# Recurrent layer with a residual sum: chunks of x of 4 steps instead of 8, loop bodies of 8 steps instead of 16

## The diff under test

Chunks have 4 steps and the bodies of all loops 8. There is one buffer of turned x and one scale of x in place of two. The maximum of a chunk is taken at its fourth predecessor's third step, and GpSimd reduces it after that step's sum. GpSimd's sum waits for the turned low half of h. SyncE's function chunk_dmas is as it was. At the start the first two chunks share one maximum, the sums of the weights are divided otherwise between ScalarE and VectorE, and fewer matmuls of zeros stand between the first products of h.

```diff
-CH = 8
-BODY = 2 * CH
-PB = 8
-PIECE = PB // 2
+CH = 4
+PB = 2 * CH
 AHEAD = PB - 1
-WARM_START = 4
+WARM_START = 6
...
-        x_turn = sb("x_turn", [P, 2, CH, M, B], F32)
+        x_turn = sb("x_turn", [P, CH, M, B], F32)
...
             def x_top_of(i, k):
                 if has_chunk(i, k):
-                    pool.wait_ge(x_max_ready, chunk_of(i, k) + 1)
+                    pool.wait_ge(x_max_ready, chunk_of(i, k) - 1)
                     pool.sem_inc(x_max_seen, 1)
                     top_of(x_top[:, :], x_max1[:, :], x_top_ready)
...
-                pool.wait_ge(h_ready, step_of(i, s) + 1)
+                if known(i) and step_of(i, s) == T - 1:
+                    pool.wait_ge(h_ready, T)
+                else:
+                    pool.wait_ge(hT_lo_ready, step_of(i, s) + 2)
                 pool.tensor_tensor(
...
-                if r == 1:
-                    x_top_of(i, k + 2)
+                if known(i) and step_of(i, s) == 0:
+                    x_top_of(0, 3)
+                if r == 2:
+                    x_top_of(i, k + 4)
...
+            def x_max_of(i, k):
+                if has_chunk(i, k):
+                    dve.wait_ge(x_raw_loaded[k % 2], 16 * J * (i + k // 2 + 1))
+                    nc.vector.tensor_reduce(x_max1[:, :], x_raw[:, k % 2, :, :].rearrange("p t c -> p (t c)"),
+                                            AX, ALU.max, apply_absolute_value=True).then_inc(x_max_ready, 1)
...
-                for d, q in due(LO_STEP, s, k):
-                    x_lo(i, k + d, q)
-                if r < 2:
-                    x_max_half(i, k + 2, r)
-                if r == 1:
-                    step_scales(i, k + 1)
-                if r in (3, 4):
-                    x_turn_half(i, k + 2, r - 3)
-                if r == 4:
-                    x_scales(i, k + 2)
+                if r == 0:
+                    x_turn_of(i, k + 3)
                 if r == 1:
-                    step_scales(i, k + 1)
+                    if not known(i) or chunk_of(i, k) > 0:
+                        step_scales(i, k + 1)
+                    x_scales(i, k + 3)
+                if r == 2:
+                    x_max_of(i, k + 4)
+                if r == 3:
+                    x_lo(i, k + 3)
...
-            for s in range(BODY):
+            for s in range(PB):
                 step(0, s)
-            with dve.Fori(1, LAST) as i:
-                for s in range(BODY):
+            with dve.Fori(1, LAST - 1) as i:
+                for s in range(PB):
                     step(i, s)
...
                     last = h_product(0, a, b, m, stop=(m, b) == (M - 1, LO))
-                    if (m, b) != (M - 1, LO):
+                    if (a, b) == (LO, HI) and m > 0:
                         warm_in(AHEAD, WARM_START)
```

More of the change, by code:

```diff
@@ L14 @@
 M = 4
-CH = 8
-BODY = 2 * CH
-PB = 8
-PIECE = PB // 2
-PIECES = CH // PIECE
+CH = 4
+PB = 2 * CH
 AHEAD = PB - 1
-HI_STEP = 10
-LO_STEP = 9
 PARTS = 2
-WARM_START = 4
+WARM_START = 6
 WARM_END = 10
 HI, LO = 0, 1
-MID = 7
+MID = 10
+W_MID = 14
 TOP = 14
@@ L45, in lstm_kernel @@
     MW = M // PARTS
-    HB = CH // 2
     NCH = T // CH
-    LAST = T // BODY - 1
+    LAST = T // PB - 1
     LOOPS = (T - AHEAD) // PB
-    assert B == Q and D == H and J == 4 and G == 4 and T % BODY == 0
+    assert B == Q and D == H and J == 4 and G == 4 and T % PB == 0
     x_units = x.rearrange("b (n t) (j c) -> n j b t c", t=CH, j=J)
@@ L72, in lstm_kernel @@
         bias_first = sb("bias_first", [P, GC], F32)
-        wx_max = sb("wx_max", [P, M + 2], F32)
+        wx_max = sb("wx_max", [P, 6], F32)
         wx_max1 = sb("wx_max1", [P, 1], F32)
@@ L91, in lstm_kernel @@
         x_floor = sb("x_floor", [P, 1], F32)
+        first_top = sb("first_top", [P, 1], F32)
         x_raw = sb("x_raw", [P, 2, CH, P], F32)
-        x_max = sb("x_max", [P, 2], F32)
+        x_max = sb("x_max", [P, 3], F32)
         x_max1 = sb("x_max1", [P, 1], F32)
@@ L97, in lstm_kernel @@
         x_exp = sb("x_exp", [P, 1], I32)
-        x_scale = sb("x_scale", [P, 2], I32)
-        x_turn = sb("x_turn", [P, 2, CH, M, B], F32)
+        x_scale = sb("x_scale", [P, 1], I32)
+        x_turn = sb("x_turn", [P, CH, M, B], F32)
         x_part = sb("x_part", [P, 2, PB, M, B], F16)
@@ L149, in lstm_kernel @@
         fixed = sem("fixed")
+        first_max_ready = sem("first_max_ready")
+        first_top_ready = sem("first_top_ready")
+        first_scale_ready = sem("first_scale_ready")
         x_max_ready = sem("x_max_ready")
@@ L179, in lstm_kernel @@
         known = lambda i: isinstance(i, int)
-        step_of = lambda i, s: BODY * i + s
+        step_of = lambda i, s: PB * i + s
         chunk_of = lambda i, k: 2 * i + k
@@ L195, in of_blocks @@
             return t.rearrange("p (a x) -> p x a", a=M)[:, :, MW * f:MW * f + MW]
-        def due(step, s, k):
-            return [(d, q) for d in range(3) for q in range(PIECES)
-                    if CH * (k + d) + PIECE * q - step == s]
         block = ctx.enter_context(nc.Block())
@@ L231, in _ @@
             load_x(0, 0)
+            load_x(0, 1)
             for m in range(M):
@@ L239, in _ @@
                 if m == 1:
-                    load_x(0, 1)
+                    sp.wait_ge(x_turned, 2)
+                    for k in range(2, 4):
+                        load_x(0, k)
                     for j in range(J):
@@ L245, in _ @@
             load_residual(0, 1)
-            for k in range(2, 4):
-                sp.wait_ge(x_turned, k - 1)
-                load_x(0, k)
             for k in range(2):
@@ L288, in _ @@
             top_of(spare[:, 1:2], spare[:, 0:1], spare_done)
-            x_top_of(0, 0)
+            pool.wait_ge(first_max_ready, 1)
+            top_of(first_top[:, :], x_max[:, 2:3], first_top_ready)
             pool.wait_ge(h0_max_ready, 1)
@@ L295, in _ @@
             top_of(wh_top[:, :], wh_max1[:, :], wh_top_ready)
-            x_top_of(0, 1)
+            x_top_of(0, 2)
             pool.sem_inc(out_ready, H_FREE)
-            for s in range(BODY):
+            for s in range(PB):
                 residual(0, s)
-            with pool.Fori(1, LAST) as i:
-                for s in range(BODY):
+            with pool.Fori(1, LAST - 1) as i:
+                for s in range(PB):
                     residual(i, s)
-            for s in range(BODY):
-                residual(LAST, s)
+            for n in (LAST - 1, LAST):
+                for s in range(PB):
+                    residual(n, s)
         @block.scalar
@@ L316, in weight_hi, with x_hi @@
                                    scale=f32v(scale[:, :])).then_inc(ready, 1)
-            def x_hi(i, k, q):
+            def x_hi(i, k):
                 if has_chunk(i, k):
                     n = chunk_of(i, k)
[L321 to L328, removed]
+                    if known(i) and n < 2:
+                        act.wait_ge(first_scale_ready, 1)
+                    else:
+                        act.wait_ge(x_scale_ready, n - 1)
+                        act.wait_ge(x_done, CH * n - CH)
+                    act.wait_ge(x_turned, n + 1)
+                    act.activation(x_part[:, HI, k % 2 * CH:k % 2 * CH + CH, :, :], x_turn[:, :, :, :], ACT.Copy,
+                                   scale=f32v(x_scale[:, :])).then_inc(x_hi_ready, 1)
             def seed(i, s):
@@ L333, in seed @@
                     if s % CH == 0:
-                        act.wait_ge(x_scale_ready, chunk_of(i, k) + 1)
-                        if known(i) and step_of(i, s) == CH:
+                        act.wait_ge(x_scale_ready, chunk_of(i, k) - 1)
+                        if known(i) and step_of(i, s) == PB:
                             act.wait_ge(bias_loaded, 16 * J)
@@ L361, in step @@
                 if known(i) and now == 0:
-                    x_hi(0, 1, 0)
-                for d, q in due(HI_STEP, s, k):
-                    x_hi(i, k + d, q)
+                    x_hi(0, 2)
+                if r == 2:
+                    x_hi(i, k + 3)
             act.sem_inc(seeded, PB)
@@ L368, in _ @@
             act.activation(spare[:, 2:3], spare[:, 0:1], ACT.Sigmoid)
[L369 to L372, removed]
+            for k in range(2):
+                x_hi(0, k)
+            for m, a in ((1, 0), (2, 0), (3, G * H // 2)):
+                act.wait_ge(wx_in[m], 16)
+                weight_sum(wx_raw, wh_part, m, a, G * H, wx_max[:, m:m + 1], wx_sums_ready)
             act.wait_ge(wx_scale_ready, 1)
@@ L375, in _ @@
                 weight_hi(wx_raw, wx_part, wx_scale, m, wx_hi_ready)
[L376 to L381, removed]
+            for m, a in ((1, 0), (2, 0), (3, G * H // 2)):
+                act.wait_ge(wh_in[m], 16)
+                weight_sum(wh_raw, wh_part, m, a, G * H, wh_max[:, m:m + 1], wh_sums_ready)
             act.wait_ge(wh_scale_ready, 1)
@@ L384, in _ @@
                 weight_hi(wh_raw, wh_part, wh_scale, m, wh_hi_ready)
-            for s in range(BODY):
+            for s in range(PB):
```

(159 more changed lines are left out.)

## The program it belongs to

```python
xW = einsum('ntd,dg->ntg', x, Wx) + b
def step(carry, xw_t):
    prev_h, prev_c = carry
    a = xw_t + prev_h @ Wh
    i, f, o = sigmoid(a[:, :H]), sigmoid(a[:, H:2*H]), sigmoid(a[:, 2*H:3*H])
    g = tanh(a[:, 3*H:])
    next_c = f * prev_c + i * g
    next_h = o * tanh(next_c)
    return (next_h, next_c), next_h
_, hs = scan(step, (h0, zeros), swapaxes(xW, 0, 1))      # 128 steps, one after the other
return x + swapaxes(hs, 0, 1)
```

## The kernel as it stood

| What | us |
|---|---|
| Median of 3 runs (lowest to highest) | 771.13 (768.13 to 771.74) |
| The profiled execution's own time | 769.05 |
| Span of the profiled execution | 767.2 |
| TensorE busy | 708.6 (92%) |
| VectorE busy | 511.8 (67%) |
| GpSimd busy | 74.2 (10%) |
| TensorE waits for the turned high half of h (line 522), 13 times | 19.5, longest 3.5 |
| TensorE waits for the turned low half of h (line 534), 13 times | 8.7, longest 1.4 |
| GpSimd idle ahead of the reduction x_top (line 263), put down to issue, 14 times | 103.3 |
| GpSimd idle ahead of the next sum (line 277), put down to issue, 14 times | 97.9 |
| A batch of 48 matmuls in an undisturbed step | 2.59 |
| VectorE's maximum over half a chunk of 8 steps (line 429) | 0.65 |
| GpSimd's sum of one step (line 277) | 0.52 |
| Raw x, from the issue of one transfer of 128 KB to its landing, median | 2.7 |

### One profiled run, no edit

How to read it: one execution, slowest core, us unless ns; L and a number is a source line. 1 busy time by engine, 2 the same in 40 slices (tenths; PEclk the granted TensorE clock), 3 DMA queues, 4 the chain that set the end, 5 groups by cost and what they waited for, 6 DMA issues and landing times.

```text
span 767.2 us, 30130 instructions
## 1 busy us (share of the span) xinstructions
PE 708.6 (92%) x12712; PEld 332.4 (43%) x12712; DVE 511.8 (67%) x1681; ACT 314.3 (41%) x834; POOL 74.2 (10%) x154
## 2 busy tenths in 40 slices
PE   1798999999998999999998999989999899999996
PEld 0354444444443444444443444434444344444442
DVE  7986767676765767557765676757676576756654
ACT  2753444444442443443433434424444344444332
POOL 0000111110010101001010010101110011101101
PEclk9999999999999999999998999999999899999999
DMA  8901120202012020301202012120302102020100
GB/s 340 252 4 28 30 56 25 57 1 63 20 27 56 27 55 0 81 2 27 55 27 56 0 31 52 27 56 8 75 0 54 30 0 55 0 56 0 28 17 15
DMA packets 54259, 34.44 MB, mean 45 GB/s; under 512 B 3392, under 2 KB 53184, under 8 KB 53184
## 3 DMA queue, kind: packets, MB, share of 16 engines
q1 hardware_dynamic: 54208, 33.90, 17.2%
HBM read 25.49 MB, written 8.39 MB: 44 GB/s over the span
## 4 chain that ended last, share of the span: by engine, by line
PE 50%; issue 27%; DVE 17%; ACT 3%; POOL 2%; DMA 0%; POOLq 0%; SPq 0%; DVEq 0%
PE gates L651 27%; PE gates L644 22%; DVE h_part L530 3%; DVE h_part L518 2%; ACT if_act L349 2%; DVE h L526 2%; DVE hT L522 1%; PE gates L685 1%; DVE fc L502 1%; ACT tc L358 1%; DVE x_max L429 1%; DVE ig L504 1%; DVE c L508 1%; POOL out_buf L277 1%; DVE wx_max L413 1%
## 5 line engine op out<-in xcount | busy, mean ns | idle before, releaser
L651 PE MATMUL gates<-wh_part,hT 128*32 128x512 f16 x6144 | 368.4, 387 | 29.2 <-DVE hT L522 19.5
L644 PE MATMUL gates<-wx_part,x_part 128*32 128x512 f16 x6144 | 356.6, 382 | 21.7 <-ACT wx_part L315 19.6
L651 PEld LDWEIGHTS gates<-wh_part,hT 128*32 128x32 f16 x6144 | 153.8, 98 | 221.3 <-DVE hT L522 57.5
L644 PEld LDWEIGHTS gates<-wx_part,x_part 128*32 128x32 f16 x6144 | 166.0, 98 | 193.0 <-issue 26.9
L349 ACT ACTIVATE if_act<-gates,unscale 128x256 f32<-128x256 f32 x128 | 60.5, 473 | 373.9 <-PE gates L651 373.9
L502 DVE TENSOR_TENSOR fc<-if_act,c 128x128 f32<-128x128 f32 x128 | 37.4, 292 | 166.6 <-ACT if_act L349 153.2
L277 POOL TENSOR_TENSOR out_buf<-h,x_res 128x128 f32<-128x128 f32 x128 | 65.9, 518 | 550.0 <-DVE h L526 452.1
L518 DVE SCALAR_TENSOR_TENSOR h_part<-tc,h_scale,o_act 128x64 f16<-128x64 f32 x254 | 67.2, 264 | 30.8 <-ACT tc L358 30.8
L338 ACT ACTIVATE gates<-bias_units,seed_scale 128x512 f32<-128x512 f32 x120 | 80.7, 673 | 3.3 <-DVE seed_scale L410 3.3
L530 DVE SCALAR_TENSOR_TENSOR h_part<-h,h_scale,h_part 128x128 f16<-128x128 f32 x127 | 78.7, 619 | 4.5
L358 ACT ACTIVATE tc<-c 128x64 f32<-128x64 f32 x256 | 60.5, 308 | 51.2 <-DVE c L508 51.2
(11 more groups left out here) (62 smaller groups left out, 136.4 us busy)
## 6 DMA issues: line engine op xcount, KB each, us to landing
x_raw<-in_x_dram SPq DMA_DIRECT2D x64, 128.0 KB, 2.7
x_res<-in_x_dram SPq DMA_DIRECT2D x64, 128.0 KB, 3.1
out_dram<-out_buf SPq DMA_DIRECT2D x60, 128.0 KB, 2.5
wx_raw<-in_L_cond_Wx_dram SPq DMA_DIRECT2D x4, 1024.0 KB, 7.2
wh_raw<-in_L_cond_Wh_dram SPq DMA_DIRECT2D x4, 1024.0 KB, 11.8
out_dram<-out_buf SPq DMA_DIRECT2D x8, 64.0 KB, 1.8
bias_units<-in_L_cond_b_dram SPq DMA_DIRECT2D x4, 64.0 KB, 6.1
h_in<-in_cond_dram SPq DMA_DIRECT2D x4, 16.0 KB, 4.6
```

The source lines that it names most:

```text
L644: last = nc.tensor.matmul(gates[Q * j:Q * j + Q, s % PB, :], x_part[:, a, s % PB, m, :], wx_part[:, b, m, j, :], start=False, stop=False, ...
L651: last = nc.tensor.matmul(gates[Q * j:Q * j + Q, s % PB, :], hT[:, s % 2, a, m, :], wh_part[:, b, m, j, :], start=False, stop=stop, skip_g ...
```

## On the chip

New time over old: 1.036, so slower.

The changed kernel took 800.03 us (median of 4 runs, 794.25 to 814.70), the kernel before 770.21 us beside it. The ratio is 1.036, with an interval of 1.029 to 1.044: slower by 3.6%. The run of 814.70 us is a slow one, more than 1.5% above the fastest, and the ratio leaves it out. The profiled execution took 802.17 us, with a span of 800.4.

What follows compares the result with a forecast made beforehand. It took the ring, about 23.1 us per chunk against TensorE's 20.7, to set the pace. Costs of 10 and 7 less gains of 3 and 2 were given as about +13 us: 785 us, range 755 to 806, slower 0.64.

Steps and rivals of the forecast that it cites:

- The ring sets the pace: GpSimd's spell and sum, SyncE's stores and loads, next maximum: about 23.1 us per chunk, above TensorE's 20.7 for four steps.
- Against the old pace the ring costs 10 us: Over the whole run, some 26 rounds, each 0.4 us over the old pace of four steps, cost 10 us.
- VectorE's loop of half the size turns back without its stall: At VectorE's loop turn, about 5.5 us per 16 steps probably goes, but the gain vanishes in the ring's waits.
- The two spells at the start cost 7 us: At the start, two GpSimd spells now follow each other and cost about 7 us more.
- fewer zeros give back 3: Ahead of the first gates, fewer matmuls of zeros give back 3 us.
- The earlier low half is worth 2 us: In the last seven steps, the low half of h comes earlier, which gives back 2 us.
- Nothing on TensorE's own instruction stream: At TensorE's own loop turns, the forecast sum has no term for a changed instruction stream.
- The forecast of 745 us for the kernel without the ring: Strongest opposite case: shorter spell or earlier landing puts the ring below TensorE's pace; four steps about 21.5 us; faster 0.24.

## Looking back

### Why the prediction was right in its mechanism, and what it missed

The main cause of the slower kernel is a ring through three engines that closes once per chunk, and chunks are now half as long. GpSimd needs 13.5 us from a chunk's maximum to its next sum (this is called the spell); that sum ends a chunk; its store and the residual load stand ahead of the next raw load in SyncE's queue; and VectorE cannot take the next maximum before that load has landed. A round took 22.8 us, the matmuls of four steps take 20.7. With raw x loaded ahead of the wait for the sums, and nothing else altered, VectorE no longer waited for raw x in the loop and the kernel fell from 800.0 to 762.8 us (four runs from 746.35 to 772.63). With the matmuls of zeros at the start as in the kernel before, on both sides, it fell from 783.3 to 736.0, that is by 47 us, and to 31 us below the kernel before.

The second cause is that TensorE stood still at some turns of its own loop, which is worth 17 us: without these stalls, and with the ring, the kernel took 783.3 us. By what it holds back, the ring is the larger of the two, 47 us against 17: without it the change wins. Counted against the kernel before, whose own pace was slowed by GpSimd's spells and by the turns of VectorE's loop, the ring's pace is only a little worse, and more than half of the measured loss came with the stalls. The traces show this stage by stage. ScalarE begins the gates of step 16 and of step 112 in the kernel before, the changed kernel, and the changed kernel with the zeros of before (start, duration, what):

```profile
146.87 0.47 ACT L349 ACTIVATE if_act<-gates,unscale 128x256 f32<-128x256 f32 x1 [2.96 <-PE gates L651]
683.32 0.47 ACT L349 ACTIVATE if_act<-gates,unscale 128x256 f32<-128x256 f32 x1 [2.84 <-PE gates L651]
```

```profile
146.45 0.47 ACT L351 ACTIVATE if_act<-gates,unscale 128x256 f32<-128x256 f32 x1 [2.89 <-PE gates L639]
715.06 0.47 ACT L351 ACTIVATE if_act<-gates,unscale 128x256 f32<-128x256 f32 x1 [2.81 <-PE gates L639]
```

```profile
149.26 0.47 ACT L351 ACTIVATE if_act<-gates,unscale 128x256 f32<-128x256 f32 x1 [2.92 <-PE gates L639]
694.09 0.47 ACT L351 ACTIVATE if_act<-gates,unscale 128x256 f32<-128x256 f32 x1 [2.83 <-PE gates L639]
```

These 96 steps took 536.5 us before, 568.6 in the changed kernel and 544.8 without the stalls: 8 us for the ring's pace over the old one, and 24 for the stalls in this profiled execution.

Point by point:

- *The ring sets the pace, at about 23.1 us.* Right, in mechanism and size. The terms: 13.5 us for GpSimd's spell (13.5 to 14.2 forecast), 0.52 for the sum, some 0.5 us for each issue by SyncE, 2.0 for the landing (2.4 forecast).
- *Against the old pace the ring costs 10 us.* About right: the rows above give 8 us, and so do 26 rounds x (22.8 - 22.5), with 90.1 / 4 = 22.5 the pace of four steps before. The old pace was itself 1.8 us above the matmuls, and what the change wins of that is swallowed by the ring's waits, as forecast.
- *VectorE's loop of half the size turns back without its stall.* Right: in the changed kernel's waits no issue time of VectorE is left, where before it had 25.2 us ahead of two lines, and the instruction transfers of 8 KB fell from 36 to 8. At its old turns TensorE had stood for up to 3.5 us and then taken 4.4 us for a batch of 2.59.
- *The two spells at the start cost 7 us, fewer zeros give back 3.* The forecast is a loss of 4. The first gates came 6.3 us earlier (51.4 for 57.7; with the zeros put back, 57.0), and at step 16 the changed kernel was 0.4 us ahead (146.45 for 146.87): the two cancel, and the 4 us did not come.
- *The earlier low half is worth 2 us, in the last seven steps.* This was wrong in place and size. In the kernel before, with nothing altered but that GpSimd's sum waits for the turned low half, the last seven steps took 36.1 us as before, and still the kernel gained 2.45%, about 19 us, to 750.8. GpSimd's sum no longer runs beside VectorE's low half, which falls from 0.62 to 0.35 us. The prediction gave that a price in the last seven steps alone; but VectorE then also comes earlier to what stands behind it, the maximum that opens GpSimd's spell and the split of x ahead of its loop's turn. The greater part of the gain lies in the step behind that turn (8.6 us for 10.7), where TensorE waited 2.0 to 2.7 us instead of 3.35 to 3.54 and at two of five turns did its next batch at full clock, in 2.8 us instead of 4.1 or more. That the shorter low half alone makes this wait so much shorter is not shown. The Trainium skill ("SBUF — State Buffer", section "SBUF: two separate sides") says that VectorE and GpSimd take a shared pair of ports in turn, also when a VectorE operation has two inputs in SBUF; the 0.62 and 0.35 us agree.
- *Nothing on TensorE's own instruction stream.* This term was put at nothing without a reason, and it is the step that failed and the second cause. With 104 matmuls of zeros less ahead of it, TensorE's loop lies elsewhere in the stream, and at four of its fifteen turns TensorE stood for 3.75 to 4.04 us, then up to 1.42 more, then ran below full clock. Putting the zeros back took the changed kernel from 800.0 to 783.3 us, with 15 instruction transfers of 16 KB instead of 50; taking them out of the kernel before made it 780.9 for 766.6 us, with 32 for 15. The Trainium skill ("Runtime: NRT & Kernel Launch", section "Instruction fetch mechanics") has the instruction store refilled in blocks of 16 KiB, and a taken branch to a block that is no longer held waits for a transfer; the packets beside each stall agree. Only these two lengths of the stream were run, so it is read from the transfers, and not shown apart, that the loop's place in the stream decides. Why it struck four turns of fifteen here and two in the other kernel is open.

So the range held the time, near its upper end, by its width and not by its sum. The sum gave 785 us (its four terms, 10 + 7 - 3 - 2, make 12 and not the 13 it says), and the changed kernel without the stalls took 783.3; the stalls, which the sum did not hold, put 17 us on top. The gain of the later sum does not show in the outcome: it is in the changed kernel too, and there the ring set the pace all the same. The forecast of 745 us for the kernel without the ring was close to the 736.0 measured with the ring opened and the zeros as before, where nothing stalls; it left 0.8 us per four steps for the spell, and four steps then took 20.8 us, hardly more than the matmuls.

How the later sum, the shorter loop and the smaller start share in the 31 us that the opened kernel, with the zeros as before, lies below the kernel before (0.9607 of its time, 766.6 us beside it) was not split further. The later sum was run alone only in the kernel before.

### What to carry to other kernels

When a chunk is halved, look for every chain that closes once per chunk, follow it through all engines and through the order of a DMA queue, and add it up: its fixed parts (here a spell of GpSimd of 13.5 us and 12 issues of some 0.5 us) do not halve with the chunk. Put the load that the next chunk needs ahead of a wait for this chunk's output. After any edit ahead of a loop, even one of dummy work, count the instruction transfers of the new profile: here extra ones stood beside stalls at the loop's turn, which no line of the loop explains.

### What the runs showed of the hardware

- One cross-partition reduction between sums on GpSimd costs much more than its 0.38 us: in the changed kernel 206.8 us of "issue" in 29 pieces stand ahead of the sums that follow a reduction (7.1 each), and 225.2 us in 29 pieces ahead of the reductions (7.8 each, part of it waiting for the maximum). What fills that time no run here shows.
- A 64 KB transfer of x took SyncE about as long to issue as one of 128 KB (0.5 us from one to the next) and landed 2.0 us after its issue against 2.7: half the size saved 0.7 us of landing and nothing of the issue.
- A stall of TensorE costs more than its own length: after 3.75 us of standing and 1.42 more, 35 matmuls took 4.03 us instead of 1.9 (35 x 54 ns), at a granted clock of 0.50 from 289.5 to 293.3 us.
